# Mixture-of-experts tail: routed rows read in two passes by choice once the last tile with rows has landed, and all rows weighed by VectorE

## The edit

The number of tiles that hold rows is taken from the routing: for each of the four scatter buffers VectorE computes 16 x ((tiles + 3 - buffer) // 4), SyncE holds the four counts in registers and waits for them, instead of for all 23 scatters, before it issues the reads. All eight reads go out on SyncE's queue, first choices first, with a semaphore for each. `gt` and `y_sb` get memory of their own. TensorE no longer adds x or weighed rows, the diagonals and six products before them are gone, and the shared units run in plain order. VectorE weighs and adds all sixteen pieces of rows, then adds the shared expert's sums from PSUM, and ScalarE's copies and store at the end are gone. The softmax weights are computed in the tile loop, not within the routing. The wait for all 23 scatters stands at the end of SyncE's program, behind the stores.

```diff
-        gt = [y_area[:, 2048 + i * F:2048 + (i + 1) * F] for i in range(2)]
-        y_sb = [y_area[:, 2560 + i * D:2560 + (i + 1) * D] for i in range(NBY)]
+        gt = [sb(f"gt{i}", [P, F])[:, :] for i in range(2)]
+        y_sb = [sb(f"y_sb{i}", [P, D])[:, :] for i in range(NBY)]
...
-        late_units = [(b, j) for b in range(BH, B) for j in range(JS) if (b, j) != (B - 1, 0)]
-        diagonal = {(b, j): [sb(f"diagonal{b}{j}{i}", [P, P]) for i in range(TOPK)] for b, j in late_units}
...
+        less_buffer = sb("less_buffer", [1, NBY])
+        landings = sb("landings", [1, NBY], I32)
...
-        y_in = [sem(f"y_in{b}") for b in range(B)]
+        y_in = [[sem(f"y_in{i}{b}") for b in range(B)] for i in range(TOPK)]
...
-        def read_rows(queue, i):
-            for b in range(B):
-                queue.dma_start(y_tok[:, b, i, :], y_by_choice[i, b]).then_inc(y_in[b], 16)
...
+
+            sp.wait_ge(landings_ready, 2)
+            _, landed = nc.values_load_multi_w_load_instructions(
+                landings[0:1, :], engines=(mybir.EngineType.SP,), min_val=2 * 16, max_val=16 * len(range(0, NTILE, NBY)))
+            for i in range(NBY):
+                sp.wait_ge(scattered[i], landed[i])
+            for i in range(TOPK):
+                for b in range(B):
+                    sp.dma_start(y_tok[:, b, i, :], y_by_choice[i, b]).then_inc(y_in[i][b], 16)
+            for b in range(B - 1):
+                sp.wait_ge(out_ready, max(b + 1, JS * b))
+                sp.dma_start(out_tiled[b], x_sb[:, b].rearrange("p j d -> p (j d)")).then_inc(out_stored, 16)
+            for j in range(JS):
+                sp.wait_ge(out_ready, JS * (B - 1) - 1 + j)
+                sp.dma_start(out_tiled[B - 1][:, j * D:(j + 1) * D], x_sb[:, B - 1, j, :]).then_inc(out_stored, 16)
+
             for i in range(NBY):
                 sp.wait_ge(scattered[i], 16 * len(range(i, NTILE, NBY)))
-            read_rows(sp, 0)
-            for b in range(BH):
-                sp.wait_ge(out_ready, JS * (b + 1))
-                sp.dma_start(out_tiled[b], x_sb[:, b].rearrange("p j d -> p (j d)")).then_inc(out_stored, 16)
-            for b in range(BH, B - 1):
-                sp.wait_ge(late_out_ready, JS * (b - BH + 1))
-                sp.dma_start(out_tiled[b], x_sb[:, b].rearrange("p j d -> p (j d)")).then_inc(out_stored, 16)
-            sp.wait_ge(out_ready, JS * BH + 1)
-            sp.dma_start(out_tiled[B - 1][:, 0:D], x_sb[:, B - 1, 0, :]).then_inc(out_stored, 16)
             sp.wait_ge(out_stored, 16 * (B - 1 + JS))
...
-            for i in range(NBY):
-                act.wait_ge(scattered[i], 16 * len(range(i, NTILE, NBY)))
-            read_rows(act, 1)
-            for n, (b, j) in enumerate(late_units):
-                act.wait_ge(weighed_ready, n + 1)
-                nc.scalar.copy(x_sb[:, b, j, :], y_acc[b][j]).then_inc(late_out_ready, 1)
-            act.wait_ge(late_out_ready, len(late_units))
-            act.dma_start(out_tiled[B - 1][:, D:2 * D], x_sb[:, B - 1, 1, :]).then_inc(out_stored, 16)
...
+            for i in range(NBY):
+                nc.vector.memset(less_buffer[:, i:i + 1], float(NBY - 1 - i))
...
+            nc.vector.tensor_scalar(landings[:, :], less_buffer[:, :], tiles_to[0:1, E:E + 1], None, ALU.add) \
+                .then_inc(landings_ready, 1)
             shared_gate(0)
+            dve.wait_ge(landings_ready, 1)
+            nc.vector.tensor_scalar(landings[:, :], landings[:, :], 2, 4, ALU.logical_shift_right,
+                                    ALU.logical_shift_left).then_inc(landings_ready, 1)
...
-            dve.wait_ge(expd_ready, 1)
-            nc.vector.tensor_reduce(exp_sum[:, :], expd[:, :, 0:E], AX.X, ALU.add).then_inc(weighing, 1)
...
-            dve.wait_ge(weighing, 1)
-            nc.vector.reciprocal(exp_inv[:, :], exp_sum[:, :]).then_inc(weighing, 1)
...
-            dve.wait_ge(weighing, 2)
-            nc.vector.tensor_tensor(weight[:, :, :], expd[:, :, E:],
-                                    exp_inv[:, :].unsqueeze(2).to_broadcast([P, NT, TOPK]), ALU.mult) \
-                .then_inc(weighing, 1)
...
-            dve.wait_ge(weighing, 3)
...
-            def diagonals_of(b, j):
-                for i in range(TOPK):
-                    nc.vector.tensor_scalar(diagonal[b, j][i][:, :], ident[:, :], weight[:, JS * b + j, i:i + 1],
-                                            None, ALU.mult).then_inc(diagonal_ready, 1)
+            def weights():
+                dve.wait_ge(expd_ready, 1)
+                nc.vector.tensor_reduce(exp_sum[:, :], expd[:, :, 0:E], AX.X, ALU.add).then_inc(weighing, 1)
+                dve.wait_ge(weighing, 1)
+                nc.vector.reciprocal(exp_inv[:, :], exp_sum[:, :]).then_inc(weighing, 1)
+                dve.wait_ge(weighing, 2)
+                nc.vector.tensor_tensor(weight[:, :, :], expd[:, :, E:],
+                                        exp_inv[:, :].unsqueeze(2).to_broadcast([P, NT, TOPK]), ALU.mult) \
+                    .then_inc(weighing, 1)
...
-                if 0 <= s - E - 4 < len(late_units):
-                    diagonals_of(*late_units[s - E - 4])
-
-            base_of(0, 1, 2)
-            dve.wait_ge(acc_ready, 2 * JS)
-            x_row = x_sb[:, 1].rearrange("p j d -> p (j d)")
-            nc.vector.tensor_tensor(x_row, bank[4][:, :], x_row, ALU.add).then_inc(base_ready, 1)
-            base_of(B - 1, 0, 2 * JS + 1)
+                if s == E + 2:
+                    weights()
             def weigh(b, i, j):
                 t = JS * b + j
                 if i == 1:
-                    dve.wait_ge(combining, min(t, JS * BH) + 1)
+                    dve.wait_ge(first_added, t + 1)
                 nc.vector.scalar_tensor_tensor(
                     out=x_sb[:, b, j, :], in0=y_tok[:, b, i, j * D:(j + 1) * D],
                     scalar=weight[:, t, i:i + 1], in1=x_sb[:, b, j, :],
-                    op0=ALU.mult, op1=ALU.add).then_inc(combining if i == 0 else out_ready, 1)
-
-            for b in range(BH):
-                dve.wait_ge(y_in[b], 16 * TOPK)
-                if b == 0:
-                    dve.wait_ge(base_ready, JS + 2)
-                for i in range(TOPK):
-                    for j in range(JS):
-                        weigh(b, i, j)
-            dve.wait_ge(y_in[B - 1], 16 * TOPK)
-            for i in range(TOPK):
-                weigh(B - 1, i, 0)
+                    op0=ALU.mult, op1=ALU.add).then_inc((first_added, second_added)[i], 1)
+            dve.wait_ge(weighing, 3)
+            dve.wait_ge(base_ready, 1)
+            for b in range(B):
+                dve.wait_ge(y_in[0][b], 16)
+                for j in range(JS):
+                    weigh(b, 0, j)
+            for b in range(B):
+                dve.wait_ge(y_in[1][b], 16)
+                for j in range(JS):
+                    weigh(b, 1, j)
+                if b == 1:
+                    dve.wait_ge(second_added, JS * B // 2)
+                    dve.wait_ge(acc_ready, 2 * JS)
+                    x_row = x_sb[:, 1].rearrange("p j d -> p (j d)")
+                    nc.vector.tensor_tensor(x_row, bank[4][:, :], x_row, ALU.add).then_inc(out_ready, 1)
+                    continue
+                for j in range(JS):
+                    if (b, j) == (0, 0):
+                        continue
+                    dve.wait_ge(second_added, JS * b + j + 1)
+                    dve.wait_ge(acc_ready, JS * b + j + 1)
+                    nc.vector.tensor_tensor(x_sb[:, b, j, :], y_acc[b][j], x_sb[:, b, j, :], ALU.add) \
+                        .then_inc(out_ready, 1)
...
-                if (b, j) in late_units:
-                    products.append((ident[:, :], x_sb[:, b, j, :]))
-                add_products(y_acc[b][j], products, True, (b, j) not in late_units).then_inc(acc_ready, 1)
...
-            pe.wait_ge(late_y_ready, NTILE - FIRST_DOWN)
-            shared_down(B - 1, 0)
-            for b, j in late_units:
-                shared_down(b, j)
-            pe.wait_ge(diagonal_ready, TOPK * len(late_units))
-            keep_warm(WARM_BEFORE_ROWS, 6)
-            for b, j in late_units:
-                pe.wait_ge(y_in[b], 16 * TOPK)
-                add_products(y_acc[b][j], [(diagonal[b, j][i][:, :], y_tok[:, b, i, j * D:(j + 1) * D]) for i in range(TOPK)],
-                             False, True).then_inc(weighed_ready, 1)
+            for b in range(BH, B):
+                for j in range(JS):
+                    if (b, j) == (B - 1, 0):
+                        pe.wait_ge(late_y_ready, NTILE - FIRST_DOWN)
+                    shared_down(b, j)
```

More of the change, by code:

```diff
@@ L19 @@
 WARM_BEFORE_TILES = 3
-WARM_BEFORE_ROWS = 6
 def adaln_moe_ffn(nc, x, ids, cond_w, cond_b, gate_w, sw1, sw2, sw3, rw1, rw2, rw3, out):
@@ L274, in adaln_moe_ffn @@
         late_y_ready = sem("late_y_ready")
-        late_out_ready = sem("late_out_ready")
         acc_ready = sem("acc_ready")
         base_ready = sem("base_ready")
```

(10 more changed lines are left out.)

## What the kernel has to compute

```python
def _swiglu(x, w1, w2, w3):
    return silu(x @ w1) * (x @ w3) @ w2

# x is (4, 256, 256); L0_cond_W is (16, 256, 256); 8 experts, F = 176, top 2, shared FS = 352
h = einsum('bsi,bio->bso', x, cond_W[ids]) + cond_b[ids][:, None, :]
xf = h.reshape(1024, 256)
y = _swiglu(xf, sw1, sw2, sw3)                       # shared expert
scores = softmax(xf @ gate_w)
weights, indices = top_k(scores, 2)
cw = zeros(1024, 8); cw[token, indices] += weights
for e in range(8):
    y = y + cw[:, e:e+1] * _swiglu(xf, rw1[e], rw2[e], rw3[e])
out = x + y.reshape(4, 256, 256)
```

## Where the time went without the edit

| | us |
|---|---|
| time before, median of 3 runs | 114.91 (112.79 to 115.57) |
| profiled execution, its own time | 113.39 |
| profiled execution, span | 111.8 |
| TensorE busy (matmul) | 103.5 (93%) |
| VectorE busy | 65.0 (58%) |
| ScalarE busy | 52.3 (47%) |
| GpSimd busy | 46.4 (42%) |
| scatters on GpSimd (L419), 23 | 23.1 busy |

### One profiled run, no edit

One profiled execution on the slowest core, in us unless ns is written; L12 is line 12 of the kernel. 1 busy time (PEld: TensorE's weight loads), 2 busy tenths in 40 slices (PEclk: granted clock), 3 DMA queues, 4 the chain that ended last, 5 costly groups with the idle time before them and its releaser, 6 DMA issues.

```text
span 111.8 us, 2215 instructions
## 1 busy us (share of the span) xinstructions
PE 103.5 (93%) x617; PEld 88.1 (79%) x617; DVE 65.0 (58%) x217; ACT 52.3 (47%) x132; POOL 46.4 (42%) x64
## 2 busy tenths in 40 slices
PE   6897999999999657999999999999999999999990
PEld 4586888777888434677899999999999997888870
DVE  1224676799972590678877675676554533123930
ACT  4045578589932102665657743546556545100021
POOL 5280088888777100005643454335435436700000
PEclk9999999999999999999999999999999999999999
DMA  2897999998988626533333333331021120029945
GB/s 45 260 301 225 321 361 356 372 386 236 254 248 256 209 53 195 183 108 102 121 109 108 104 100 122 123 100 50 5 94 41 53 93 0 0 47 345 399 152 188
DMA packets 16737, 19.08 MB, mean 171 GB/s; under 512 B 2338, under 2 KB 13718, under 8 KB 16726
## 3 DMA queue, kind: packets, MB, share of 16 engines
q1 hardware_dynamic: 13158, 12.49, 36.1%
q0 software_dynamic: 1984, 4.46, 11.7%
q10 hardware_dynamic: 1584, 1.99, 5.5%
HBM read 12.64 MB, written 7.21 MB: 178 GB/s over the span
## 4 chain that ended last, share of the span: by engine, by line
PE 63%; POOL 14%; DMA 9%; issue 8%; ACT 2%; ACTq 1%; DVE 1%; SPq 0%; POOLq 0%
PE bank L854 49%; POOL rows_by_expert L399 12%; PE bank L1022 5%; PE bank L987 5%; DMA rows_by_expert<-h_area,slot 3%; DMA h_area<-in_L_cond_b_dram 3%; PE bank L866 3%; DMA h_area<-rows_by_expert 2%; POOL sh_area L406 2%; ACT hT_area L445 1%; PE bank L841 1%; PE bank L951 1%; SPq L342 0%; PE bank L881 0%; DVE hT_area L564 0%
## 5 line engine op out<-in xcount | busy, mean ns | idle before, releaser
L419 POOL DMA_INDIRECT _out_by_choice_and_token<-y_area,dest x23 | 23.1, 1006 | 37.9 <-issue 14.4
L854 PE MATMUL bank<-w_all,hsT_hi 128*128 x72 | 21.6, 342 | 0.0
L399 POOL DMA_INDIRECT rows_by_expert<-h_area,slot x16 | 16.0, 1001 | 10.0 <-DVE slot L641 6.2
L854 PE MATMUL bank<-hT_area,sh_area 128*128 128x512 f32 (+1 forms) x72 | 17.1, 395 | 0.0
L854 PEld LDWEIGHTS bank<-hT_area,sh_area 128*128 128x128 f32 (+1 forms) x72 | 12.8, 179 | 3.6
L769 DVE TENSOR_TENSOR y_area<-y_area,bank 128x176 f32<-128x176 f32 x23 | 7.7, 335 | 10.6 <-ACT y_area L514 10.6
L854 PEld LDWEIGHTS bank<-w_all,hsT_hi 128*128 128x128 f32 x72 | 13.0, 188 | 0.0
L854 PE MATMUL bank<-sh_raw,gated 128*128 128x256 f32 (+1 forms) x48 | 11.1, 380 | 0.9 <-DVE gated L574 0.9
L514 ACT ACTIVATE y_area<-bank 128x176 f32<-128x176 f32 x23 | 7.3, 317 | 9.7 <-PE bank L854 9.6
L854 PE MATMUL bank<-w_all,hsT_lo 128*128 x36 | 11.5, 320 | 0.0
L559 DVE TENSOR_TENSOR hsT_lo<-bank,hsT_hi 128x256 fp32r<-128x256 f32 x18 | 7.6, 423 | 6.7 <-ACT hsT_hi L510 6.7
(11 more groups left out here) (130 smaller groups left out, 200.4 us busy)
## 6 DMA issues: line engine op xcount, KB each, us to landing
h_area<-rows_by_expert SPq DMA_DIRECT2D x23, 128.0 KB, 2.0
raw<-in_L_ffn_rw_dram SPq DMA_DIRECT2D x16, 176.0 KB
raw<-in_L_ffn_rw_dram SPq DMA_DIRECT2D x2, 704.0 KB
rows_by_expert<-x_area SPq DMA_DIRECT2D x8, 128.0 KB
y_area<-_out_by_choice_and_token SPq DMA_DIRECT2D x4, 256.0 KB, 4.5
y_area<-_out_by_choice_and_token ACTq DMA_DIRECT2D x4, 256.0 KB, 5.1
out_dram<-x_area SPq DMA_DIRECT2D x3, 256.0 KB, 2.9
sh_raw<-in_L_ffn_sw_dram SPq DMA_DIRECT2D x2, 352.0 KB, 4.4
```

Of the source, the lines that this page charges most:

```text
L399: nc.gpsimd.indirect_dma_start(out=rows_dram, out_offset=bass.IndirectOffsetOnAxis(ap=slot[:, i, t:t + 1], axis=0), in_=h_sb[:, t, :], in_ ...
L419: nc.gpsimd.indirect_dma_start(out=y_dram, out_offset=bass.IndirectOffsetOnAxis(ap=dest[:, j:j + 1], axis=0), in_=y_sb[j % NBY], in_offset ...
L854: last = nc.tensor.matmul(dst, w, v, start=start and n == 0, stop=stop and n == len(operands) - 1)
```

## Expected

From about 94 us a tail bounds the kernel; TensorE and VectorE end close together, last addition near 105.2, plus 2.3 us store: span 107.6 against 111.8. 114.9 - 4.2 = 110.7; predicted 110.9 us, range 109.0 to 113.2.

## Timing with the edit

New time over old: 0.966, so faster.

The changed kernel takes 109.98 us (median of 10 runs, 108.2 to 112.93), beside 113.01 us (112.2 to 115.57) for the kernel before in the runs taken for this comparison: ratio 0.966, 95% interval 0.961 to 0.972. Put beside the kernel before once more, with nothing altered, it had 0.973 (0.965 to 0.982). Some executions of either kernel take some per cent longer, most of them with a lower granted clock, and the ratios compare only the faster ones, so that 0.966 is not the quotient of the two medians. The profiled execution took 109.37 us, with a span of 107.7 (111.8 before).

A forecast was written before the change was run, and what follows sets the result against it.

The forecast's parts named there:

- the reads had waited for empty tiles: Before the final reads: the scatter issued at 90.22 is the last moving rows, so reads go at about 92.7, not 99.10.
- TensorE's remainder: At the kernel's end: seven shared units of 1.33 us each remain on TensorE, ending near 104.6.
- VectorE's remainder: At the kernel's end: 16 weighings at 0.41 us plus PSUM additions, some 9 us, last addition near 105.2.
- both engines end close together: At the kernel's end: TensorE's products end near 104.6 and VectorE's last addition near 105.2.
- The store's tail: After the last addition: the last store follows with the old tail, 109.48 to 111.8, 2.3 us.
- The rival: VectorE's serial work, single queue at perhaps half rate: last addition 110.5 not 105.2, span 112.8, time near 115.9; slower: 0.04.

## Review

### Why the prediction was right, and where its steps were off

Predicted were 110.9 us (109.0 to 113.2) and a span of 107.6; measured were 109.98 us, a ratio of 0.966, and a span of 107.7.

**The cause of the gain is the two halves of the change together; neither has it alone.** The stretch from the start of the shared expert's second-layer products that follow the tile loop to the end of the last write into the output tile went from 14.22 to 9.79 us, 4.43 us less. In the profiled executions it took:

| | TensorE finishes three of eight units | VectorE weighs and adds all |
|---|---|---|
| reads after all 23 scatters | 14.22 us (kernel before) | 15.90 us |
| reads after the last scatter with rows | 14.22 us | 9.79 us (changed kernel) |

With early reads alone the kernel ran at 1.000 (0.997 to 1.003) of the time before: rows waited in SBUF while TensorE went through the same 11.36, 0.67 and 2.61 us of products. With VectorE's share alone it ran at 1.012 (0.993 to 1.031): TensorE ended at 103.42, but the first rows came at 100.76, and VectorE's serial work then ran to 110.07. Only where the rows are there early can VectorE do its 16 weighings beside TensorE's products. The kernel before had its reads on two queues and the three others on one; what two queues would have made of the 15.90 us was not tested.

**That the reads had waited for empty tiles** was right. The scatter issued at 90.22 was read as the last with rows, and the reads were put at 92.7. They went out at 93.13, 1.55 us after GpSimd's instruction for the last tile with rows (90.60 to 91.58); 2.39 us passed from its start to its landing. From the start of that scatter to the reads 2.5 us were forecast, and 2.53 passed. Against 99.10 the reads were 5.97 us earlier; by itself a head start like that is worth nothing at the end, as the table shows.

**TensorE's remainder** was put at seven units of 1.33 us, ending at 104.6; it took 9.25 us and ended at 104.86, 0.26 late, as the loop before it had ended 0.38 us late.

**VectorE's remainder** was put at about 9 us of work with the last addition near 105.2. It ended at 105.40. The work was 9.7 us: the 16 weighings took 0.44 us each where 0.41 had been forecast, and the additions 2.6 us. That both engines end close together was right. With two weighings (0.87 us) left out, the same stretch took 9.78 us in place of 9.79, with VectorE waiting 0.56 us for TensorE; in a second trace of the changed kernel itself it took 9.78 us, with VectorE waiting 0.21 us. With the softmax weights back in the routing it took 10.04 us (94.10 to 104.14), and with 12 warm products in place of 3 before the first tile 9.92; there VectorE was the later one. A last addition right behind TensorE's last product ends 0.53 us after it, and in those two executions it ended 0.79 and 0.67 us after it. So the two paths lie within about a quarter of a microsecond of each other where the rows are early, one way or the other, and taking work from VectorE alone would gain little.

**The store's tail** was taken over as 2.3 us and took 2.30.

**The rival**, VectorE's serial chain behind a single queue at half its rate, did not come. The eight reads of 2.1 MB were issued within 3.65 us and the DMA view shows 154 to 410 GB/s in its slices from 94.6 us, after a start at 92 to 133, somewhat below the 375 to 433 that two queues showed in most slices before; VectorE waited for them only 1.32 and 0.18 us. A span like the rival's 112.8 us came only where the reads waited for all 23 scatters, 112.5 us.

**What the prediction did not have** is a change before the tile loop. It took the loop as it was, and the loop ended 0.38 us later, although its first products began at 41.10 and not 42.42 us. TensorE's timeline, 34 to 60 us, before and then changed:

```profile
42.42 0.44 PE L987 MATMUL bank<-ident,h_area 128*128 128x128 f32 x2 [1.78 <-DMA h_area<-rows_by_expert]
...
43.51 1.45 PE L854 MATMUL bank<-raw,hsT 128*128 x4
```

```profile
41.10 0.94 PE L985 MATMUL bank<-ident,h_area 128*128 128x128 f32 x4 [1.42 <-DMA h_area<-rows_by_expert]
42.19 2.29 PE L854 MATMUL bank<-raw,hsT 128*128 x4 [0.15 <-issue]
```

In the changed kernel the granted clock of TensorE was at half between 44 and 46 us, and the first tile's four products took 2.29 us in place of 1.45. The mean clock stayed above 0.99 in these shares of the runs:

| | runs |
|---|---|
| kernel before, beside the experiments | 14 of 25 |
| changed kernel | 3 of 18 |
| changed, softmax weights in the routing (ratio 0.948) | 4 of 4 |
| changed, 12 warm products in place of 3 before the first tile (ratio 0.959) | 5 of 7 |
| early reads alone, weights in the routing | 10 of 10 |

So some 1 to 2% more was left there. That TensorE's idle time before the first rows bears on it is supported by the warm products, which change nothing else, though the interval of their ratio (0.952 to 0.966) overlaps both of the changed kernel (0.961 to 0.972, and 0.965 to 0.982 when run together). That the move of the weights caused it is not shown: the kernel before had the weights in the routing too, and lost the clock in 11 of 25 runs, and the kernel whose reads waited for all 23 scatters had them in the tile loop and kept the clock there in its profiled execution; its loop ended at 94.17 us where that of the changed kernel ended at 95.61 and 97.42 in two executions. What stays open is which edit made the fall more frequent, and why the first rows came anywhere between 40.9 and 43.3 us.

**How much of the agreement is luck.** The mechanism was right, and the shares of both halves are measured; the closeness of the numbers is in part luck. In the span, 107.6 against 107.7, a loop that ended 0.38 us late met a tail stretch 0.2 us shorter than forecast (9.79 us against the 9.97 from 95.23 to 105.2). In the time, the forecast began from 114.91 us, the median of three runs, 1.9 above the 113.01 of ten, and expected 4.0 us less; the medians lie 3.0 us apart, and the changed kernel had a mean clock below 0.99 in 10 of its 12 runs here. The two errors nearly cancel, which leaves the 0.9 us between 110.9 and 109.98. As a ratio the prediction was 110.9 / 114.91 = 0.965, and the measured one, of the faster executions, is 0.966.

### What to carry to other kernels

Where two engines and a transfer meet at the end of a kernel, cost each of them to its own end before counting what a change saves: here reads that went out six microseconds earlier were worth nothing until the work had also left the engine that ended last, and moving the work made the profiled end 1.68 us longer until the reads were early. Fixed numbers of tiles that are set for the worst routing put empty work on the path of whoever waits for the last; a count from the routing takes it off. And look at the clock row ahead of the part that was changed, in several runs, since an edit far from it can go with a slower stretch.

### What the runs showed of the hardware

- Scatters that move nothing, because all their rows are out of bounds, still cost GpSimd what others do: in the kernel before the last four, after which the DMA view shows hardly any bytes, took 0.98 us each, as did those ahead of them, which brought bursts of about 130 KB. The reads behind the last of them went out 1.26 us after its end (97.84 to 99.10).
- The clock can fall after short idle times of TensorE. In the changed kernel's profile TensorE was idle for 1.42 us before the first rows and did 0.94 us of products from 41.10, and the clock was at half until about 46. In the eight profiled executions this first wait was 0.52, 0.92 and 1.31 us in three that kept the clock, 1.42, 1.58, 2.04 and 3.15 us in the four that lost it, and 1.78 us in the kernel before, which kept it; so the length of this wait does not decide it alone. The rows show both levels only, 1.00 and 0.50, and means of them; so says the Trainium skill, TensorE: Matmul & The Clock Gate, "What's actually happening" (1.2 GHz and 2.4 GHz), and the trace agrees.
- A chain of waits names one engine even where two end nearly together: in the changed kernel it named VectorE, whose last addition began 0.11 us behind TensorE's last product, and with 0.87 us less of VectorE's work the tail stretch was as long.
